# Gathers in groups of six and five where they were in groups of four

### What does this kernel compute?

```python
# layer 2, one score per edge
S_src = node_emb @ ws_src.T                     # [6250, 16]
score = S_src[src, etype] + S_dst[dst, etype] + s_rel[etype]
# ... softmax per (dst, etype), weighted sum, softmax over relations

# layer 3, twice (W1, then W2 on relu of the first result)
xj = x[src]                                     # [100000, 128]
for r in range(4):
    m = m + (edge_type == r)[:, None] * (xj @ W[r])
m = m * edge_weight[:, None]
out = segment_sum(m, dst) + x @ root + bias
```

### What was edited?

In `relation_scores` the size of a group goes from 4 to 6, so a part of 24 has 4 groups and not 6. In `rgcn_sums` a part of 16 is cut into groups of 6, 5 and 5 and no longer into four of 4. The last gather of each group there counts on one of three semaphores, one for each group of a part, where it was one of two in turn. What a group waits for stays: the last gather of the group two back, and all but the last of the group before. The number, order, size and targets of the gathers stay, and so does SyncE's report after each part of 16.

```diff
-GROUP = 4
+SCORE_GROUP = 6
+ROW_GROUPS = (6, 5, 5)
...
-                HEADS_T, TAILS_T = CT - CT // GROUP, CT // GROUP
+                HEADS_T, TAILS_T = CT - CT // SCORE_GROUP, CT // SCORE_GROUP
...
-                                    turn, place = divmod(s, GROUP)
+                                    turn, place = divmod(s, SCORE_GROUP)
...
-                                    if place == 0 and (again or s >= GROUP):
-                                        pool.wait_ge(landed.sem, landed.at(i * (32 * HEADS_T) + turn * (16 * (GROUP - 1))))
+                                    if place == 0 and (again or s >= SCORE_GROUP):
+                                        pool.wait_ge(landed.sem, landed.at(i * (32 * HEADS_T) + turn * (16 * (SCORE_GROUP - 1))))
...
-                                for t in range(places.start, places.stop):
-                                    turn, place = divmod(t, GROUP)
-                                    if place == 0 and (again or turn >= 2):
-                                        pool.wait_ge(last_landed[turn % 2].sem, last_landed[turn % 2].at(i * (8 * TAILS_R) + 16 * (turn // 2)))
+                                end = places.start
+                                for g, size in enumerate(ROW_GROUPS):
+                                    first, end = end, end + size
+                                    back = g - 2 if g >= 2 else g - 2 + len(ROW_GROUPS)
+                                    if again or c > 0 or g >= 2:
+                                        pool.wait_ge(last_landed[back].sem, last_landed[back].at(i * (16 * PARTS) + 16 * (c + (g >= 2))))
                                         pool.sem_inc(issuing.sem, 1)
-                                    if t == places.start:
-                                        pool.wait_ge(idx_ready.sem, idx_ready.at(i * (RP // RC) + c + 1))
+                                    if g == 0:
+                                        pool.wait_ge(idx_ready.sem, idx_ready.at(i * PARTS + c + 1))
                                         pool.sem_inc(issuing.sem, 1)
-                                    if place == 0 and (again or t >= GROUP):
-                                        pool.wait_ge(landed.sem, landed.at(i * (16 * HEADS_R) + turn * (16 * (GROUP - 1))))
+                                    if again or c > 0 or g > 0:
+                                        pool.wait_ge(landed.sem, landed.at(i * (16 * HEADS_P * PARTS) + 16 * (c * HEADS_P + first - places.start - g)))
                                         pool.sem_inc(issuing.sem, 1)
-                                    pool.indirect_dma_start(
-                                        rows3[:, t, :], None, table,
-                                        bass.IndirectOffsetOnAxis(ap=idx[:, t:t + 1], axis=0))\
-                                        .then_inc((last_landed[turn % 2] if place == GROUP - 1 else landed).sem, 16)
+                                    for t in range(first, end):
+                                        pool.indirect_dma_start(
+                                            rows3[:, t, :], None, table,
+                                            bass.IndirectOffsetOnAxis(ap=idx[:, t:t + 1], axis=0))\
+                                            .then_inc((last_landed[g] if t == end - 1 else landed).sem, 16)
```

More of the change, by code:

```diff
@@ L38 @@
 assert ROUNDS * 4 * RING == TILES and RING > CP + 2 and sum(STREAM_GROUPS) == 2 * RING
-assert RP % RC == 0 and RP >= NW - 1 + RC and RP * LAPS > NTP and STEPS < NPAIR * 2 * CP + 1
+assert sum(ROW_GROUPS) == 2 * RC and RP % RC == 0 and RP >= NW - 1 + RC and RP * LAPS > NTP and STEPS < NPAIR * 2 * CP + 1
 G = 7
@@ L1652, in once @@
                                         bass.IndirectOffsetOnAxis(ap=idx[:, s:s + 1], axis=0))\
-                                        .then_inc((last_landed[turn % 2] if place == GROUP - 1 else landed).sem, 16)
+                                        .then_inc((last_landed[turn % 2] if place == SCORE_GROUP - 1 else landed).sem, 16)
                         once(0, False)
@@ L1970, in rgcn_sums @@
                 idx_ready, issuing, pairs_in, stepped = (signal(n) for n in ("rg_idx", "issuing", "rg_pairs_in", "rg_stepped"))
-                landed, last_landed = signal("rg_landed"), (signal("rg_last_landed0"), signal("rg_last_landed1"))
-                HEADS_R, TAILS_R = 2 * RP - 2 * RP // GROUP, 2 * RP // GROUP
-                OF_PART = 2 * RC // GROUP
+                landed, last_landed = signal("rg_landed"), [signal(f"rg_last_landed{g}") for g in range(len(ROW_GROUPS))]
+                PARTS = RP // RC
+                HEADS_P = 2 * RC - len(ROW_GROUPS)
                 rows3 = rows_in[:, :].rearrange("p (t c) -> p t c", c=D)
@@ L2010, in _ @@
                             for c in range(RP // RC):
-                                sp.wait_ge(landed.sem, landed.at(i * (16 * HEADS_R) + (c + 1) * (16 * (GROUP - 1) * OF_PART)))
+                                sp.wait_ge(landed.sem, landed.at(i * (16 * HEADS_P * PARTS) + (c + 1) * (16 * HEADS_P)))
                                 for sig in last_landed:
                                     sp.sem_inc(issuing.sem, 1)
-                                    sp.wait_ge(sig.sem, sig.at(i * (8 * TAILS_R) + (c + 1) * (8 * OF_PART)))
+                                    sp.wait_ge(sig.sem, sig.at(i * (16 * PARTS) + (c + 1) * 16))
                                 sp.sem_inc(pairs_in.sem, RC)
@@ L2018, in rgcn_sums @@
                 stage_end(rg_idx=LAPS * (RP // RC), rg_pairs_in=LAPS * RP, rg_stepped=NCH * CP,
-                          rg_landed=16 * HEADS_R * LAPS, rg_last_landed0=8 * TAILS_R * LAPS, rg_last_landed1=8 * TAILS_R * LAPS)
+                          rg_landed=16 * HEADS_P * PARTS * LAPS, **{f"rg_last_landed{g}": 16 * PARTS * LAPS for g in range(len(ROW_GROUPS))})
         tables()
```

### Where does the old version spend its time?

One profiled execution on the slowest core, in us unless ns is written; L12 is line 12 of the kernel. 1 busy time (PEld: TensorE's weight loads), 2 busy tenths in 40 slices (PEclk: granted clock), 3 DMA queues, 4 the chain that ended last, 5 costly groups with the idle time before them and its releaser, 6 DMA issues. The chain is left out here.

```text
span 8317.4 us, 104523 instructions
## 1 busy us (share of the span) xinstructions
PE 3482.5 (42%) x21852; PEld 2732.6 (33%) x21854; DVE 3809.3 (46%) x8874; ACT 1968.6 (24%) x5233; POOL 3624.0 (44%) x3965
## 2 busy tenths in 40 slices
PE   3445544455344444444344457224223334323332
PEld 1344444444233333344232223123223223222322
DVE  5444444444644444444653457896223323223323
ACT  1333333333134334343322234102000001000001
POOL 1443444433144444443136640031666664566664
PEclk7676766667656556566666678656565566655555
DMA  3433333333332222222110111001111112211111
GB/s 115 121 108 101 111 104 103 107 105 96 108 91 83 79 83 82 82 80 67 50 53 27 34 41 57 9 0 57 50 45 44 44 45 69 64 44 44 44 44 49
DMA packets 371163, 569.63 MB, mean 68 GB/s; under 512 B 86858, under 2 KB 247772, under 8 KB 370524
## 3 DMA queue, kind: packets, MB, share of 16 engines
q0 software_dynamic: 140272, 311.94, 13.8%
q1 hardware_dynamic: 230764, 256.45, 9.3%
HBM read 509.24 MB, written 58.86 MB: 68 GB/s over the span
## 5 line engine op out<-in xcount | busy, mean ns | idle before, releaser
L682 POOL DMA_INDIRECT ring<-kv_table,idx x1568 | 1493.5, 952 | 1957.8 <-ACT pv L771 1272.3
L1999 POOL DMA_INDIRECT rows_in<-rel_table,idx x1568 | 1490.6, 951 | 815.2 <-issue 549.6
L1196 PE MATMUL ps_s<-rows_in,onehot 128*128 x3520 | 734.5, 393 | 1636.9 <-SPq L2015 1140.8
L1196 PEld LDWEIGHTS ps_s<-rows_in,onehot 128*128 128x128 f32 x3520 | 682.2, 297 | 1689.1 <-issue 1687.6
L891 DVE TENSOR_TENSOR key<-ps_q,key 128x528 f32<-128x528 f32 x440 | 306.7, 707 | 1518.5 <-remote 1089.9
L1223 DVE TENSOR_TENSOR acc<-acc,ps_s 128x128 f32 x880 | 252.6, 287 | 1462.7 <-PE ps_s L1196 1133.6
L815 PE MATMUL ps_s<-pv,lent 128*128 128x136 f32 x3520 | 821.7, 387 | 106.1 <-DVE acc L874 94.1
L829 PE MATMUL ps_q<-qsplit,st 128*128 x5280 | 500.3, 255 | 775.6 <-DVE key L891 413.8
L815 PEld LDWEIGHTS ps_s<-pv,lent 128*128 128x128 f32 x3520 | 707.2, 280 | 145.1 <-DVE acc L874 117.3
L829 PEld LDWEIGHTS ps_q<-qsplit,st 128*128 128x128 bf16 x5280 | 411.4, 112 | 859.8 <-issue 835.6
L1726 PE MATMUL ps_f<-s_split,at_lo 128*128 128x392 bf16 x2112 | 502.6, 397 | 370.3 <-DVE found L1783 242.4
(11 more groups left out here) (320 smaller groups left out, 4977.9 us busy)
## 6 DMA issues: line engine op xcount, KB each, us to landing
dl_row<-dloc_slots SPq DMA_DIRECT2D x132, 640.0 KB
eb<-in_edge_attr SPq DMA_DIRECT2D x440, 128.0 KB
ring<-kv_table,idx POOLq DMA_INDIRECT x1568
rows_in<-rel_table,idx POOLq DMA_INDIRECT x1568
flags<-flag_rows SPq DMA_DIRECT2D x88, 168.0 KB
rel_table<-y_out SPq DMA_DIRECT2D x14, 1024.0 KB, 4.3
lo_row<-lo_rows SPq DMA_DIRECT2D x44, 256.0 KB
rel_table<-y_out SPq DMA_DIRECT2D x14, 768.0 KB, 3.6
```

The source lines that it names most:

```text
L682: pool.indirect_dma_start(ring3[:, s % (2 * RING), :], None, kv_table, bass.IndirectOffsetOnAxis(ap=idx[:, s:s + 1], axis=0))\
L1196: last_mm = pe.matmul(to, one(n, j), ring_rows(places[m], j), start=(j == 0), stop=(j == 1))
L1999: pool.indirect_dma_start(rows3[:, t, :], None, table, bass.IndirectOffsetOnAxis(ap=idx[:, t:t + 1], axis=0))\
```

### How long did it take before?

| | before |
|---|---|
| median of 3 runs | 8329.44 us (8327.16 to 8348.35) |
| profiled execution: time, span | 8319.25 us, 8317.4 us |
| busy in the span: TensorE (PE) | 3482.5 us, 42% |
| busy: VectorE (DVE) | 3809.3 us, 46% |
| busy: ScalarE (ACT) | 1968.6 us, 24% |
| busy: GpSimd (POOL) | 3624.0 us, 44% |
| mean granted clock of TensorE | 0.643 of full speed |
| packets of the software queue (the gathers) | 140272, 311.94 MB, 13.8% of 16 engines' span |
| score gathers (L1650), first and last start | 4273.3 to 4929.8 us |
| row gathers of the sums (L1999), first and last start | 5829.4 to 8264.7 us |

### What was predicted before the run?

The prediction took GpSimd, issuing gathers one after another, to set the two sums, with VectorE last in the score stage. From 8329.4 us it took 80 for the sums and 6 for the scores: 8243 us, range 8226 to 8262.

### Faster or slower?

Run time went up by 3.7%.

The changed kernel takes 8640.4 us (median of 9 runs, 8630.53 to 8674.99) against 8328.3 us (10 runs) for the kernel before: a ratio of 1.0372, 95% interval 1.0342 to 1.0401. The forecast was 8243 us. The profiled execution took 8682.98 us, its span is 8681.2 us.

A forecast was written before the change was run, and what follows sets the result against it.

The forecast's parts named there:

- 98 borders fewer in the sums save GpSimd some 80 us: Two sums: 98 parts with three borders, not four, each 0.82 us over a plain gap, about 80 us saved.
- Whatever GpSimd saves there should come off the time: Two sums: GpSimd sets them; the matmul line idles 1636.9 us, 1140.8 awaiting landed parts, so its saving of 80 us shows.
- In the score stage VectorE keeps its rate beside the gathers, or works in their gaps; the change is worth 15 us or nothing: Score stage: gathers ending 35 us earlier are worth 15 us if VectorE's rate holds, else nothing; 6 us taken.
- the 35 us allowed for: Score stage: 36 of 108 borders go, each worth 0.98 us over a plain gap, up to 35 us of GpSimd.
- The rate of 0.50: Score stage: VectorE makes 0.50 instructions per us while gathers are issued, 0.87 afterwards; the 15 us assumes that rate holds.
- The strongest way to a slower kernel is that transfers pile up and each border wait grows: Sums: waits grow 0.5 us on 294 borders, 147 us against 80, giving about 8390 us; slower had chance 0.02.

### Why was the prediction wrong?

**The cause.** The kernel became 3.7% slower because TensorE's signals that a matmul is done arrive late while GpSimd issues gathers with few pauses, and the larger groups removed pauses. Of the 364 us that the profiled execution is longer, 222 us lie in the score stage (from the first score gather to VectorE's last look-up of a score, its instruction `found`) and 107 us in the two sums. With the score gathers alone in groups of six the kernel is 3.2% slower than the kernel before; the same groups with a pause of about 1.35 us written into the middle of each make it 2.2% faster than the kernel before. The score stage takes 1208.5 us in the one and 767.6 us in the other, and the median time from a matmul's recorded end to its semaphore's recorded update is 12.46 us in the one and 0.07 us in the other. The row gathers alone in groups of 6, 5 and 5 cost 1.0%; one written pause in each part of 16 removes the backlog behind them and leaves 0.4%.

**"98 borders fewer in the sums save GpSimd some 80 us": right in itself.** A border is the wait between two groups of gathers. GpSimd's idle time before the row gathers fell by 84.2 us, and a border still cost 1.19 us against 1.18.

**"Whatever GpSimd saves there should come off the time": this step failed.** The forecast took TensorE's large idle time, ended by the report that a part of 16 gathers had landed, for slack that would stay. It was slack only while TensorE's signals reached VectorE soon: VectorE waits for them before it adds a product and before it makes the next weighted matrices, for which TensorE waits in turn. With the changed kernel in the sums VectorE's adds waited for late signals: updates for which the profile finds no instruction that had just ended ("remote") ended 1054.0 us of their idle time, where it was 266.9 us. TensorE's wait for reports fell from 1140.8 to 137.2 us and its wait for VectorE's matrices rose from 89.7 to 705.2 us. The ring of rows ran full, GpSimd waited 88.3 us for TensorE (14.9 us before), and 47 us and 43 us of backlog appeared behind the last gathers of the two sums.

**"In the score stage VectorE keeps its rate beside the gathers, or works in their gaps; the change is worth 15 us or nothing": this step failed, and cost the most.** GpSimd was done 50 us sooner, more than the 35 us allowed for. But VectorE's rate beside the gathers fell from 0.49 to 0.14 instructions per us, and the stage grew by 222 us, from 987.3 to 1209.5. The rate of 0.50 was read as a property of the stage. It depends on how often GpSimd pauses: groups of three raise it to 0.74, groups of six with written pauses to 0.80. The low rate was visible before the change, 0.50 beside the gathers and 0.87 after them, as was the label: 108.0 us of waits "remote" at the look-ups. It stood on the page before at its largest in a stage that the change doesn't touch, beside the gathers of an earlier layer in groups of six and five (no run changed that stage, so its cause isn't shown):

```profile
L891 DVE TENSOR_TENSOR key<-ps_q,key 128x528 f32<-128x528 f32 x440 | 306.7, 707 | 1518.5 <-remote 1089.9
```

I left open whether VectorE was held up by the gathers, and then priced that case at zero, as if gaps only moved its work. With fewer gaps the signals come later over the whole stretch, and not in the gaps alone: in the changed kernel 10 of 52 late signals have their update inside a pause, and pauses are 14% of that time. So removing gaps takes away more work than fits into them.

**"The strongest way to a slower kernel is that transfers pile up and each border wait grows": the side was named, the mechanism was wrong.** Border waits did not grow.

**Is VectorE locked out by GpSimd?** That is the next reading of such a trace, and the traces speak against it as the main cause. A `found` takes 1030 ns in every one of these kernels, VectorE's semaphore instruction follows within 0.05 us of a late update, and its next arithmetic within 0.4 us. VectorE's own signals are not late either: ScalarE starts on the result of a `found` 0.35 us after its end in the median and never later than 0.79 us, in all eight traces. The Trainium skill, "SBUF — State Buffer", section "Who interferes with whom", states that a VectorE instruction with at most one SBUF input, outside the two-port modes, does not contend with GpSimd; the look-up reads one tensor from SBUF (beside one scalar per partition) and one from PSUM, and the trace agrees: 1030 ns beside the gathers as after them. The same section says that "PE and ACT never wait on anyone". That concerns SBUF ports; in this kernel the matmuls ran on while their signals came up to tens of microseconds late.

**What stays open.** The traces show that the updates are late, not what holds them; the ends of matmuls are modelled in the profile, so a late write of the last result would look the same. A pause stops GpSimd's issuing and lets gathers in flight land as well; which of the two helps was not separated. Nor do pauses alone set the delay: with row gathers in groups of four its median in the sums is 0.58 and 0.78 us in the first trace, and 0.01 us in the traces of groups of four on the faster chips.

### What carries over to other kernels?

An engine that issues gathers back to back can slow others that wait for nothing of it: before removing its pauses, look for waits "remote" and for a low rate of the other engines beside it ("remote" is idle time ended by a signal whose sender had long been done), and compare with the same stage once it has ended. Price a pause by what the others get done because of it, not only by what it costs the engine that pauses. If a wait is removed, test a cheap pause in its place: here, with the score gathers in groups of six, a write of 0.55 us and a wait for it in the middle of each group gave 438 us back.

### What did the runs show of the hardware that was not expected?

- TensorE's completion signals are recorded 0.01 us after the matmul when GpSimd issues nothing. Beside score gathers every 1.25 us in groups of six the median delay is 10 to 12 us; in the changed kernel a matmul that ended at 4539.38 us was signalled at 4625.19 us. VectorE's signals to ScalarE beside the same gathers led to a start 0.35 us later in the median.
- The delay depends steeply on the pauses: beside the score gathers a median of 12.46 us with 71 pauses over 0.5 us among 432 gathers, 1.97 us with 110 (on the first chip), 0.45 us with 140 and 0.07 us with 144, which are longer, 1.35 us in the median against 0.98. Updates that are not recorded make such medians too long; paired with the look-up that waits, the medians are 25.7, 2.5, 0.36 and 0.36 us, and 0.36 us once the gathers have ended.
- SyncE's own instructions slow down too: in the changed kernel between 4572 and 4583 us its register instructions took 0.70 to 1.40 us each, against 0.03 to 0.06 us at 5205 us, after the gathers. Beside the score gathers 18 of its 60 register, branch and semaphore instructions took over 0.5 us, after them none of 263.
- TensorE's granted clock follows: beside the score gathers a mean of 0.52 of full speed in the changed kernel, where TensorE executed 434 matmuls in 607.8 us, and 0.85 with the written pauses, where it executed 2691 in 699.0 us.
